# Indices kept with their frame's offset, small-channel squares contracted row by row on TensorE, and both normalisations in one place on VectorE

## What was changed

Four things at once. The top-8 indices are written with 0 or 196 added by a per-partition operand, so that the gather and the scatter use the register as it is, and the runtime check of the registers' bounds is left out. The squares of the 64 small channels are no longer added to the large ones by GpSimd: TensorE contracts them in two row-tiled matmuls into the same accumulation. The transition branch is normalised on VectorE together with the local branch, in instructions over both. GpSimd's order becomes: absolute sums, gather, scatter.

```diff
@@ TensorE
             def stats(n, branch, bank):
-                pe.wait_ge(sq_summed, 2 * n + (branch + 1))
+                pe.wait_ge(sq_ready, 2 * n + (branch + 1))
                 for p in range(2):
-                    last = mm(PS[:, bank + p, 0:PT], ONES[:], SQ[:, branch, p, :], start=True, stop=True)
+                    mm(PS[:, bank + p, 0:PT], ONES[:], SQ[:, branch, p, :], start=True, stop=False)
+                for p in range(2):
+                    last = mm(PS[:, bank + p, 0:PT], ONES[HALF[p]], SQ[HALF[p], branch, 2, :], start=False, stop=True)
                 last.then_inc(stats_done, 1)
@@ ScalarE: rsqrts and weigh
-                act.wait_ge((normed, normed_trans)[branch], n + 1)
+                act.wait_ge(normed, n + 1)
...
-                act.wait_ge(normed_trans, k + 2)
+                act.wait_ge(normed, k + 2)
@@ GpSimd
-            def sum_abs(q):
+            def sum_abs(q, behind_scatter):
                 pool.wait_ge(gathered, q)
+                if behind_scatter:
+                    pool.wait_ge(scattered, q - QB)
                 pool.wait_ge(abs_ready, 2 * q + 2)
...
-            def sum_squares(n, branch):
...
-            def norm_transition(n, j):
...
                     yield i // 2, i % 2, nc.values_load_multi_w_load_instructions(
                         IDX[QUAD * i:QUAD * i + 1, number(b, j) & (2 * QB - 1), :], engines=[pool.engine],
-                        min_val=0, max_val=HW - 1)[1]
+                        min_val=0, max_val=PT - 1,
+                        skip_runtime_bounds_check_because="an index of the 8 largest of 196 values, plus 0 or 196")[1]
...
-                        last = nc.gpsimd.tensor_copy(G[:, :, col:col + 1], src[:, :, ds(token + f * HW, 1)])
+                        last = nc.gpsimd.tensor_copy(G[:, :, col:col + 1], src[:, :, ds(token, 1)])
...
-                        at = place[:, :, ds(token + f * HW, 1)]
+                        at = place[:, :, ds(token, 1)]
                         last = tt(at, at, Z[:, :, col:col + 1], ALU.add)
...
-            def step(b, j, with_stats=True, with_fuse=True, with_local=True):
+            def step(b, j, with_fuse=True):
                 q = number(b, j)
-                if with_stats:
-                    norm_transition(q - 2, back(b, j, 2)[1])
-                sum_abs(q)
-                if with_local:
-                    sum_squares(q - 1, 0)
-                    pool.wait_ge(sq_summed, 2 * q - 1)
-                else:
-                    pool.wait_ge(abs_summed, q + 1)
-                gather(b, j)
-                if with_local:
-                    pool.wait_ge(gathered, q + 1)
-                    sum_squares(q - 1, 1)
-                if with_fuse:
-                    pool.wait_ge(sq_summed, 2 * q)
-                    scatter(*back(b, j, 4))
+                sum_abs(q, with_fuse)
+                pool.wait_ge(abs_summed, q + 1)
+                gather(b, j)
+                if with_fuse:
+                    scatter(*back(b, j, 4))
-            def chain_step(b, with_a=True):
+            def chain_step(b, with_scatter=True, with_a=True):
                 q = number(b, 0)
-                norm_transition(q - 2, 2)
-                if with_a:
-                    sum_abs(q)
-                sum_squares(q - 1, 0)
-                if with_a:
-                    pool.wait_ge(sq_summed, 2 * q - 1)
+                if with_a:
+                    sum_abs(q, with_scatter)
+                    pool.wait_ge(abs_summed, q + 1)
                     gather(b, 0)
-                    pool.wait_ge(gathered, q + 1)
-                sum_squares(q - 1, 1)
-                pool.wait_ge(sq_summed, 2 * q)
                 scatter(b - 1, 0)
@@ VectorE
+            for i in range(4):
+                v.memset(OFFS[QUAD * i:QUAD * (i + 1)], float(HW * (i % 2)))
...
-            def norm_local(n, j):
-                dve.wait_ge(newton_c, 2 * n + 3)
-                at = NRM[:, 0, j, 0:2, :]
-                tt(at, at, RY[:, 0, :, :], ALU.mult)
+            def norm_both(n, j):
+                dve.wait_ge(newton_c, 2 * n + 4)
+                at = NRM[:, :, j, 0:2, :].rearrange("p b t n -> p b (t n)")
+                tt(at, at, RY[:].rearrange("p b t n -> p b (t n)"), ALU.mult)
                 for p in range(2):
-                    at = NRM[HALF[p], 0, j, 2, :]
-                    last = tt(at, at, RY[HALF[p], 0, p, :], ALU.mult)
+                    at = NRM[HALF[p], :, j, 2, :]
+                    last = tt(at, at, RY[HALF[p], :, p, :], ALU.mult)
                 last.then_inc(normed, 1)
...
-                v.tensor_copy(IDX[:, q & (2 * QB - 1), :], IDN[:]).then_inc(topk_step, 1)
+                ts(IDX[:, q & (2 * QB - 1), :], IDN[:], OFFS[:], None, ALU.add).then_inc(topk_step, 1)
```

More of the change, by code:

```diff
@@ L108, in build @@
         EPSC = sb("EPSC", [128, 1])
+        OFFS = sb("OFFS", [128, 1])
         WARM = sb("WARM", [128, 1])
@@ L207, in build @@
         sq_ready = sem("sq_ready")
-        sq_summed = sem("sq_summed")
         w1_done = sem("w1_done")
@@ L219, in build @@
         normed = sem("normed")
-        normed_trans = sem("normed_trans")
-        normed_big = sem("normed_big")
         weighted = sem("weighted")
@@ L979, in _ @@
             pool.memset(DLB[:, T + 1, :], 0.0).then_inc(consts_set, 1)
-            pool.sem_inc(normed_trans, 1)
             pool.wait_ge(consts_set, CONSTS)
-            def sum_abs(q):
+            def sum_abs(q, behind_scatter):
                 pool.wait_ge(gathered, q)
+                if behind_scatter:
+                    pool.wait_ge(scattered, q - QB)
                 pool.wait_ge(abs_ready, 2 * q + 2)
@@ L1046, in scatter @@
                         col = column(p, f, j, r)
-                        at = place[:, :, ds(token + f * HW, 1)]
+                        at = place[:, :, ds(token, 1)]
                         last = tt(at, at, Z[:, :, col:col + 1], ALU.add)
                 last.then_inc(scattered, 1)
-            def step(b, j, with_stats=True, with_fuse=True, with_local=True):
+            def step(b, j, with_fuse=True):
                 q = number(b, j)
-                if with_stats:
-                    norm_transition(q - 2, back(b, j, 2)[1])
-                sum_abs(q)
-                if with_local:
-                    sum_squares(q - 1, 0)
-                    pool.wait_ge(sq_summed, 2 * q - 1)
-                else:
-                    pool.wait_ge(abs_summed, q + 1)
-                gather(b, j)
-                if with_local:
-                    pool.wait_ge(gathered, q + 1)
-                    sum_squares(q - 1, 1)
-                if with_fuse:
-                    pool.wait_ge(sq_summed, 2 * q)
-                    scatter(*back(b, j, 4))
-            def chain_step(b, with_a=True):
-                q = number(b, 0)
-                norm_transition(q - 2, 2)
-                if with_a:
-                    sum_abs(q)
-                sum_squares(q - 1, 0)
-                if with_a:
-                    pool.wait_ge(sq_summed, 2 * q - 1)
+                sum_abs(q, with_fuse)
[4 more added lines that the diff above has]
+            def chain_step(b, with_scatter=True, with_a=True):
+                q = number(b, 0)
+                if with_a:
+                    sum_abs(q, with_scatter)
+                    pool.wait_ge(abs_summed, q + 1)
                     gather(b, 0)
-                    pool.wait_ge(gathered, q + 1)
-                sum_squares(q - 1, 1)
-                pool.wait_ge(sq_summed, 2 * q)
                 scatter(b - 1, 0)
[L1083 to L1087, removed]
+            for j in range(QB):
+                step(0, j, False)
+            chain_step(1, False)
             with pool.Fori(2, B) as b:
@@ L1093, in _ @@
                 step(B - 1, j)
-            chain_step(B, False)
-            norm_transition(NQ - 1, QB - 1)
-            pool.wait_ge(normed_trans, NQ + 1)
+            chain_step(B, True, False)
             for j in range(1, QB):
@@ L1366, in step @@
                     newton(q - 2, 1, 6)
-                    norm_local(q - 2, back(b, j, 2)[1])
+                    norm_both(q - 2, back(b, j, 2)[1])
                 delta(q, j)
@@ L1410, in chain_step @@
                 take_turned(c)
-                norm_local(q - 2, 2)
+                norm_both(q - 2, 2)
                 tconv(n, at, 0, with_a)
@@ L1450, in _ @@
             newton(NQ - 1, 1, 6)
-            norm_local(NQ - 1, QB - 1)
+            norm_both(NQ - 1, QB - 1)
             for j in range(QB):
```

## The computation

```python
ph = patch @ down_w.T + down_b                       # 768 -> 192
delta = difference of ph to the frame before
local = _ln(gelu(conv3x3(ph)) @ lpw.T)               # layer norm over 192 channels
transition = _ln(mlp(gelu(conv_t(delta)) @ tpw.T))   # layer norm over 192 channels
sal = abs(delta).mean(-1); _, idx = top_k(sal, 8)    # 8 tokens of each frame
anchor = (ph + delta)[idx]                           # gathered
out = attention over the frames of a clip (anchor)
anchor_map = zeros.at[idx].add(out), layer norm
g = softmax(gates(mean |delta|, mean out))
fused = g0 * local + g1 * transition + g2 * anchor_map
patch_out = patch + fused @ up_w.T + up_b
```

## The kernel as it stood

| what | value |
|---|---|
| time, median of 3 | 3935.39 us (3935.36 to 3949.85) |
| profiled execution: time, span | 3930.37 us, 3928.5 us |
| granted TensorE clock, mean | 0.938 |
| TensorE busy | 3340.9 us, 85% |
| VectorE busy | 2681.5 us, 68% |
| ScalarE busy | 1577.1 us, 40% |
| GpSimd busy | 1945.5 us, 50% |

### Its profile

One profiled execution on the slowest core, in us unless ns is written; L12 is line 12 of the kernel. 1 busy time (PEld: TensorE's weight loads), 2 busy tenths in 40 slices (PEclk: granted clock), 3 DMA queues, 4 the chain that ended last, 5 costly groups with the idle time before them and its releaser, 6 DMA issues. The chain is left out here.

```text
span 3928.5 us, 61178 instructions
## 1 busy us (share of the span) xinstructions
PE 3340.9 (85%) x13160; PEld 1656.3 (42%) x13160; DVE 2681.5 (68%) x3996; ACT 1577.1 (40%) x2291; POOL 1945.5 (50%) x4691
## 2 busy tenths in 40 slices
PE   6888888888888988989888888888889888798876
PEld 3444444444443444444444444444444444344433
DVE  4776776757767676677766767667676766767663
ACT  2543434434444344344344344344443443434440
POOL 4555454454545546455455554545455454554632
PEclk9989999999999999999999999999999999999988
DMA  4124243342333333343332433423334333334236
GB/s 135 71 78 140 84 148 115 108 148 100 124 115 132 124 124 124 100 146 126 124 124 99 148 112 111 148 100 124 115 119 137 112 112 115 133 123 139 93 105 188
DMA packets 233682, 473.64 MB, mean 121 GB/s; under 512 B 18753, under 2 KB 215681, under 8 KB 216641
## 3 DMA queue, kind: packets, MB, share of 16 engines
q1 hardware_dynamic: 233280, 469.23, 35.7%
HBM read 314.25 MB, written 154.93 MB: 119 GB/s over the span
## 5 line engine op out<-in xcount | busy, mean ns | idle before, releaser
L1032 POOL COPY G<-PD 128x2 f32 x2048 | 720.5, 412 | 456.3 <-issue 336.5
L445 PE MATMUL PS<-FU,W 128*128 128x392 f32 x1536 | 658.4, 572 | 335.3 <-POOL FU L1048 180.6
L1048 POOL TENSOR_TENSOR FU<-FU,Z 128x2 f32 x2048 | 517.4, 293 | 503.0 <-issue 485.0
L1232 DVE SCALAR_TENSOR_TENSOR XC<-PS,VP,XC 128x784 f32<-128x784 f32 x384 | 385.8, 1028 | 450.9 <-PE PS L449 437.4
L398 PE MATMUL PS<-XA,WD 128*128 128x392 f32 x1536 | 570.8, 523 | 25.3 <-issue 24.4
L998 POOL TENSOR_TENSOR SQ<-SQ 64x392 f32<-64x392 f32 x256 | 278.0, 1086 | 625.6 <-ACT SQ L812 545.4
L445 PEld LDWEIGHTS PS<-FU,W 128*128 128x128 f32 x1536 | 316.9, 218 | 640.8 <-issue 274.6
L1196 DVE SCALAR_TENSOR_TENSOR CVB<-PHB,VA,CVB 128x826 f32<-128x826 f32 x512 | 551.5, 1077 | 36.6 <-issue 30.5
L398 PEld LDWEIGHTS PS<-XA,WD 128*128 128x128 f32 x1536 | 302.2, 201 | 278.0 <-issue 100.9
L480 PE MATMUL PS<-TV,W1P 128*128 128x392 f32 x768 | 328.0, 552 | 77.9 <-ACT TV L816 53.1
L822 ACT ACTIVATE H<-PS,VP 128x784 f32<-128x784 f32 x192 | 175.6, 915 | 508.1 <-PE PS L482 508.1
(11 more groups left out here) (199 smaller groups left out, 4676.3 us busy)
## 6 DMA issues: line engine op xcount, KB each, us to landing
XA<-xp SPq DMA_DIRECT2D x128, 1176.0 KB, 6.5
XC<-xp SPq DMA_DIRECT2D x384, 392.0 KB, 3.7
out<-XC SPq DMA_DIRECT2D x384, 392.0 KB, 3.5
W<-w SPq DMA_DIRECT2D x1, 1056.0 KB, 5.9
W<-w SPq DMA_DIRECT2D x2, 528.0 KB, 8.4
XA<-xcls SPq DMA_DIRECT2D x1, 768.0 KB, 6.2
outcls<-XA SPq DMA_DIRECT2D x1, 768.0 KB, 3.3
WD<-wdown SPq DMA_DIRECT2D x1, 576.0 KB, 3.8
```

What stands on the lines that cost most here:

```text
L445: mm(PS[:, bank + p, 0:PT], UP[:, 0, 128 * m:128 * m + 128], FU[:, par(k), p, :], start=True, stop=False)
L1032: last = nc.gpsimd.tensor_copy(G[:, :, col:col + 1], src[:, :, ds(token + f * HW, 1)])
L1048: last = tt(at, at, Z[:, :, col:col + 1], ALU.add)
L1232: stt(out=XC[:, slot, :, :], in0=banks(bank, 2), scalar=VP[:, KH + m:KH + m + 1], in1=XC[:, slot, :, :], op0=ALU.add, op1=ALU.add).then_in ...
```

## On the chip

New time over old: 0.9277, so faster.

The kernel after takes 3653.47 us (median of 4, 3652.25 to 3654.58) against 3935.38 us before: a ratio of 0.9277, with a 95% interval of 0.9254 to 0.93.

What follows compares the result with a forecast made beforehand. TensorE was taken to set the pace of each step. Terms: -238 us of waits, +120 us matmuls, +25 us VectorE, -123 in sum, 3935 to 3812; said 3805 us for work brought forward, range 3745 to 3885.

Steps and rivals of the forecast that it cites:

- The step that failed first: GpSimd's queue, without squares' sums and normalisation, scatter right after gather: scatter ends before TensorE asks, removing 180.6 us of waits.
- the emptied queue alone: GpSimd without sums of squares or normalisation, scatter following gather at once; claimed to end TensorE's 180.6 us scatter wait.
- the forecast's cause: GpSimd's emptied queue lets the scatter end earlier; about 238 us of TensorE's idle time goes.
- the 130 us given to it: Whole kernel: the gain forecast for the change, with 3805 us predicted.
- The idle time removed: TensorE's waits for GpSimd's scatter and squares' sums: 180.6 + 57.5 = 238 us taken away.
- The price of the new matmuls: TensorE's path: 128 row-tiled pairs behind the statistics, 0.8 to 1.05 us each, 100 to 135 us, summed as 120.
- The step of the forecast that counted only idle time: TensorE's scatter waits, 34 of about 5.3 us, counted by length: 180.6 us within the 238 us removed.
- The first and the fourth term: On TensorE: 238 us of waits for scatter and squares' sums removed; 120 us of row-tiled matmuls added.
- the added normalisation: VectorE's normalising of the small and large transition channels, 1.7 to 2 us a step, mostly hidden; 25 us shows.
- a gain of 30 us at the head of the attention step: Chain step: part of VectorE's 73 us wait for gathered tokens goes, say 30 us.

Runs made afterwards that it cites:

- the index part alone: Kernel before with only the 196 offset added when indices are written, registers used as they are and runtime bounds checks left out: 3659.91 us, ratio 0.9281.

## Looking back

### Why the forecast had the direction right and the size wrong

**The main cause.** The kernel before was held up by when the scatter on GpSimd ended, and the runtime checks of the token registers set that: eight register operations of 147 ns and eight assertions of 18 ns ahead of each of 512 groups of eight tokens, so that a gap ahead of a group was mostly about 2.2 us, where 0.2 to 0.8 us are left without them. The kernel before with the checks alone taken out took 3660.6 us against 3941.9 us, a ratio of 0.9286 (0.9271 to 0.9302). The whole change has 0.9277 (0.9254 to 0.93). So leaving the checks out alone is worth all that was measured. Of the 268 us by which its span fell in the profiled executions, 185 us are idle time of TensorE (its wait for the scatter went from 180.6 to 17.6 us, that for GpSimd's sums of squares from 57.5 to 10.8 us), and 83 us are the same 13160 passes done in less time (3340.9 to 3258.3 us).

**The step that failed first: the checks were priced at nothing, and the emptied queue alone does not end the wait.** The forecast said that GpSimd's queue, freed of the sums of squares and of a normalisation, with the scatter right behind the gather, would let the scatter end before TensorE asks for it. With the whole change but with the checks and the register additions kept, that was not so: TensorE still waited for the scatter 34 times, 69.4 us in all, where the whole change leaves 5.0 us. That kernel took 3723.0 us, 219 us less than before. So the forecast's cause is real and by itself worth more than the 130 us given to it, but it is not needed: with the checks left out, the squares in row-tiled matmuls, the joint normalisation and the new order add nothing measurable (3653.5 us against 3659.9 us with the index part alone, with overlapping intervals of their ratios). What one way has brought, the other cannot bring again.

**The idle time removed: right as a number.** The forecast took away 180.6 us of waiting for the scatter and 57.5 us for the sums of squares, 238 us together. They went down to 5.0 us and nothing: 233 us. The missing checks did part of it, which the forecast had put on the emptied queue alone.

**The price of the new matmuls: right as busy time, wrong as time of the kernel.** The forecast was 120 us; the row-tiled pairs take 119.1 us. But it put all of them on the path and nothing against them. Between the kernel with the checks alone left out and the whole change, TensorE's busy time rose by 113 us and its idle time fell by 123 us (402 to 279 us). Against the kernel before, the up projection's waits for the residual (88.0 to 51.3 us) and for VectorE's Newton step (66.7 to 13.6 us) shrank by 90 us. They lie largely in the first step of each clip: in one of them TensorE waited 3.78 us for the Newton step and 2.46 us for a residual before, and for neither after. In every kernel here that leaves the squares to GpSimd the wait for the Newton step is 61 to 82 us, and in every one that has them on TensorE it is 12 to 14 us; how the one brings the other was not isolated. With the squares put back on GpSimd and everything else as after, the kernel was not 119 us faster but 70 us slower, 3723.7 us: TensorE waited 78.6 us for the scatter again, and 96 us more for the Newton step and the residual together.

**The term that was missing: the clock behind a wait.** The forecast priced a wait of 4 to 6 us by its length. It costs again after it ends: in the kernel before, TensorE idled for 4 us, and in the next 5 us its granted clock was 0.70 in the mean, between the levels of 1.2 and 2.4 GHz. The eight passes of the up projection took 4.41 us, where eight such passes at full clock take 2.80 to 2.90 us. The step of the forecast that counted only idle time failed here, and the timeline of the kernel before already had such slow passes. Over the run, 1536 equal passes of the up projection took 658.4 us before and 573.2 us after, 85.2 us less. Not all of that stood behind the scatter: with only the checks left out the same passes took 609.9 us, 48.5 us less, and before, a wait of 3.78 us for the Newton step was followed by eight passes in 4.33 us as well. The kernel before with eight idle matmuls put into two of these waits of each clip took 3876.4 us, a ratio of 0.9838 (0.982 to 0.9856), with nothing else changed: 65 us are regained by keeping TensorE busy, and where the two traces were compared at the same step the eight passes took 2.80 us. The Trainium skill, "TensorE: Matmul & The Clock Gate", section "What's actually happening", says that "the default state is throttled, and activity releases the throttle"; this run agrees, as useless activity made the useful passes fast.

**The sum put right.** Scatter and sums of squares -233 us, slower passes of the up projection -85 us, its other waits -90 us, new matmuls +119 us: -289 us. TensorE's waits in the attention fell by another 15 us, and those ahead of the down projection grew by 29 us; with 3 us of small differences that is the 278 us by which the span fell. The first and the fourth term were in the forecast; the two between them, 175 us, were not, and they are the larger part of what it missed. The sum is an account of one trace of each kernel; of its terms, only the slow passes were tested by a run made for them.

**VectorE's share.** The forecast gave the added normalisation 25 us, and a gain of 30 us at the head of the attention step. VectorE's busy time did not rise at all (2681.5 to 2681.3 us), so the 25 us did not come. VectorE's wait for the gathered tokens fell from 73.0 to 4.8 us, but its wait for TensorE's product right behind rose from 6.9 to 87.5 us; on TensorE 15 us were gained. With the transition branch's normalisation back on GpSimd the kernel took 3698.1 us, 45 us more than after, and VectorE was busy for 84 us longer with less work: its 64-partition multiplications of 392 columns took 1532 ns, where those of 784 columns take 1046 ns after. What VectorE would save in work it lost beside GpSimd's multiplications, which started with its own.

**What stays open.** With the checks left out, each part cost time when it was moved alone, the squares (with GpSimd's new order, 3698.1 us) and the normalisation (3723.7 us) against 3659.9 us with neither, and together they cost nothing (3653.5 us). The trace with the normalisation moved alone shows the scatter in the middle of VectorE's normalisation, sixteen tokens in 7.39 us; that this overlap makes the loss was not isolated by a run of its own. Nor was it tried why TensorE's waits ahead of the down projection grew, from 24.4 to 52.9 us. In the clips looked at they stand in the first step, and slow passes follow them there too: ten passes in 6.52 us, at a granted clock of 0.54.

### What to carry to other kernels

Look at the sequencer's own rows (register operations, assertions) of an engine that works through many small instructions with runtime addresses: a gap put down to "issue" that repeats at each load of registers may be work that can be left out. Here it was the check of indices that are in range by the way they are made, and leaving it out was worth the whole change. Price a TensorE wait of some microseconds by its length plus the slow passes behind it, read from the same matmuls elsewhere in the trace. Before work is moved off an engine that ends last, ask by how much its end must come forward: beyond that, a second way to the same end brings nothing, so try the cheapest first and alone.

### What the runs showed of the hardware that was not expected

- Matmuls whose result nobody reads paid for themselves: 8 ahead of the wait for the scatter, in each of two steps per clip, took 135.6 us of TensorE's time and made the kernel 1.6% faster.
- The register checks cost 1.32 us for a group of eight tokens, as much as the eight scatter-adds themselves (1.25 us).
- GpSimd's instructions and VectorE's hinder each other when both read tensors from SBUF: 16 scatter-adds took 7.39 us beside VectorE's tensor-tensor instructions, while 8 take 1.25 us alone, and VectorE's multiplication of 392 columns took 1532 ns in the mean where GpSimd's normalisation started with it, and 935 ns in the kernel before, where that came mostly later. The Trainium skill, "SBUF — State Buffer", section "SBUF: two separate sides", says of the port pair shared by the two that it is "an exclusive lock, not a bandwidth split", taken by whichever starts first, a VectorE instruction with two SBUF inputs or a GpSimd one that reads SBUF, while the other waits. The rows agree in direction; no run here measured one instruction against one.
